# A graph layer on one core: ScalarE's roots earlier in its order, node rows rectified with the bias alone, VectorE scaling and adding the bias row by row

## The diff under test

In the node loop ScalarE rectifies `x - mean` with a bias only, in place of scaling by the inverse deviation too; VectorE computes the negated mean right behind the statistics, and later multiplies each row by the inverse deviation and adds `bp` in one operation per row, where it had added `bp` to 8 rows at a time. ScalarE takes the third and fourth chunk of a block behind the root of the following loop pass. In the edge step ScalarE runs the roots right behind the evacuated sums, the exponentials ahead of the turned targets, and the second half of the rectified rows at the end of the step.

```diff
             def nodes_relu(d, c):
-                act.wait_ge(d_rs, d + 1)
-                par = d % 2
+                act.wait_ge(d_mean, d + 1)
                 for t in range(8 * c, 8 * c + 8):
                     ins = act.activation(DO[d % DR][:, t, :], DX[d % DR][:, t, :], ACT.Relu,
-                                         bias=dnm[par][:, t:t + 1], scale=drs[par][:, t:t + 1])
+                                         bias=dnm[d % 2][:, t:t + 1])
                 ins.then_inc(d_relued, 1)
...
             for i in range(-2, NB):
                 nodes_roots(i)
-                relus_next = i + 2 < NB
-                if relus_next:
+                if -1 <= i < NB - 1:
+                    nodes_relu(i + 1, 2)
+                    nodes_relu(i + 1, 3)
+                if i + 2 < NB:
                     nodes_relu(i + 2, 0)
                 if i >= 0:
                     turned_chunk(i, 0)
                     turned_chunk(i, 1)
-                if relus_next:
+                if i + 2 < NB:
                     nodes_relu(i + 2, 1)
...
-                if relus_next:
-                    nodes_relu(i + 2, 2)
-                    nodes_relu(i + 2, 3)
...
                     turned_sums(s)
-                if whole or s + 3 < B:
-                    relus(s + 3, 1 - par, 1)
                 if whole or s > -3:
                     roots(s, par, whole)
                     if nxt:
                         for h in range(2):
                             turned_ends(b, h)
+                if whole or 0 <= s + 1 < B:
+                    exps(s + 1)
                 if whole or s >= 1:
                     turned(s - 1)
-                if whole or 0 <= s + 1 < B:
-                    exps(s + 1)
                 if nxt and (whole or s > -3):
                     for h in range(2):
                         queries(b, h)
                 if whole or s >= 1:
                     mlp(s - 1)
+                if whole or s + 3 < B:
+                    relus(s + 3, 1 - par, 1)
...
             def nodes_bias(d):
                 for c in range(NCH):
                     dve.wait_ge(d_relued, NCH * d + c + 1)
-                    o = DO[d % DR][:, 8 * c:8 * c + 8, :]
-                    ins = dve.tensor_tensor(o, o, rows(bp_b[:, :], 8), ALU.add)
+                    for t in range(8 * c, 8 * c + 8):
+                        o = DO[d % DR][:, t, :]
+                        ins = dve.scalar_tensor_tensor(o, o, drs[d % 2][:, t:t + 1], bp_b[:, :],
+                                                       ALU.mult, ALU.add)
                 ins.then_inc(d_biased, 1)
...
             def nodes_statistics(d):
                 dve.wait_ge(d_in[d % DR], 32 * (d // DR + 1))
                 if d:
-                    dve.wait_ge(d_rs, d)
+                    dve.wait_ge(d_mean, d)
...
                 ins.then_inc(d_xstats, 1)
+                dve.wait_ge(d_xstats, d + 1)
+                if d >= 2:
+                    dve.wait_ge(d_relued, NCH * (d - 1))
+                dve.tensor_scalar(dnm[d % 2][:, :], dstats[:, 0:NT, 1], -1.0, None, ALU.mult)\
+                   .then_inc(d_mean, 1)
...
                 dve.reciprocal(drs[par][:, :], dsd[:, :]).then_inc(d_inv, 1)
                 dve.wait_ge(d_inv, i + 3)
-                if i + 2 < NB:
-                    dve.scalar_tensor_tensor(dnm[par][:, :], dstats[:, 0:NT, 1], -1.0,
-                                             drs[par][:, 0:NT], ALU.mult, ALU.mult)\
-                       .then_inc(d_rs, 1)
```

More of the change, by code:

```diff
@@ L207, in gnn_layer @@
         d_biased = sem("d_biased")
-        d_sd, d_rs, d_inv = sem("d_sd"), sem("d_rs"), sem("d_inv")
+        d_sd, d_mean, d_inv = sem("d_sd"), sem("d_mean"), sem("d_inv")
         z2_ready = [sem(f"z2_ready{c}") for c in range(NCH)]
```

## The computation

```python
h = jnp.maximum(_layernorm(x, axis=-1), 0.0)
# graph layer on h, with residual h:
n1 = _layernorm(h, ln1_g, ln1_b)
q, k, v = n1 @ Wq + bq, n1 @ Wk + bk, n1 @ Wv + bv      # 2 heads of 64
e = edge_attr @ We
alpha = jnp.sum(q[tgt] * (k[src] + e), axis=-1) / math.sqrt(C)
a = segment_softmax(alpha, tgt)
agg = segment_sum(a * (v[src] + e), tgt)
out = agg @ Wp + bp + h
o = _layernorm(out, ln2_g, ln2_b)
o = jax.nn.gelu(o @ W1 + b1, approximate=False) @ W2 + b2
return x + o + out
```

## Where the time went without the edit

| what | value |
|---|---|
| median of 3 runs | 1732.11 us (1728.81 to 1732.56) |
| the profiled execution | 1727.94 us, span 1726.2 us |
| mean granted clock of TensorE | 0.85 |
| busy: TensorE, VectorE, ScalarE, GpSimd | 1221.0, 1249.9, 1210.6, 1266.2 us |
| one node iteration (reciprocal to reciprocal, 412.57 to 434.73) | 22.16 us |
| one edge step (evacuation of sums, 1200.36 to 1220.98) | 20.62 us |
| VectorE waiting for the node roots, whole kernel | 127.2 us in 26 waits |
| VectorE waiting for the exponentials, whole kernel | 93.6 us in 49 waits |
| ScalarE waiting for the transposed sums | 104.2 us in 49 waits |

### Its profile

How to read it: one execution, slowest core, us unless ns; L and a number is a source line. 1 busy time by engine, 2 the same in 40 slices (tenths; PEclk the granted TensorE clock), 3 DMA queues, 4 the chain that set the end, 5 groups by cost and what they waited for, 6 DMA issues and landing times.

```text
span 1726.2 us, 26136 instructions
## 1 busy us (share of the span) xinstructions
PE 1221.0 (71%) x6932; PEld 971.9 (56%) x6932; DVE 1249.9 (72%) x3986; ACT 1210.6 (70%) x2805; POOL 1266.2 (73%) x1287
## 2 busy tenths in 40 slices
PE   0177666677766676888787878787787777877851
PEld 0044444444444455777676767676676666766740
DVE  2566665666666546788888888888888888888853
ACT  0477887777788756677777777777777777777640
POOL 4777777777777777777777776777777778754464
PEclk9987878888888788788989898988989988888985
DMA  2535555544555434444444444344333333333221
GB/s 56 124 102 145 148 146 148 143 123 138 138 148 147 139 106 122 115 132 140 127 127 128 128 134 147 123 132 128 118 120 117 116 121 117 120 122 108 72 95 29
DMA packets 105173, 210.94 MB, mean 122 GB/s; under 512 B 29226, under 2 KB 41487, under 8 KB 101987
## 3 DMA queue, kind: packets, MB, share of 16 engines
q1 hardware_dynamic: 56296, 136.41, 25.4%
q0 software_dynamic: 48816, 73.87, 16.4%
HBM read 110.55 MB, written 103.51 MB: 124 GB/s over the span
## 4 chain that ended last, share of the span: by engine, by line
PE 36%; ACT 30%; DVE 23%; issue 7%; SPq 2%; DMA 1%; POOL 1%; DVEq 1%; ACTq 0%; POOLq 0%
PE tp L583 14%; ACT DO L807 8%; DVE rec L1266 7%; ACT aug_d L879 5%; DVE xst L1119 4%; ACT L863 3%; ACT L887 3%; PE hid_ps L599 3%; DVE hid L1246 3%; PE k_ps L599 3%; PE v_ps L607 2%; PE res_ps L607 2%; PE tp L724 2%; ACT L816 2%; ACT z2eT L899 2%
## 5 line engine op out<-in xcount | busy, mean ns | idle before, releaser
L524 POOL DMA_INDIRECT out<-G,scati x392 | 424.8, 1084 | 121.7 <-issue 118.4
L485 POOL DMA_INDIRECT G<-in_x,srci x392 | 387.6, 989 | 138.1 <-issue 119.1
L485 POOL DMA_INDIRECT G<-in_x,dstg x392 | 392.5, 1001 | 119.5 <-issue 119.5
L807 ACT ACTIVATE DO<-DX,dnm,drs 128x64 f32<-128x64 f32 x800 | 272.4, 428 | 21.3 <-DVE dnm L1082 21.3
L583 PE MATMUL tp<-ident,z 128*128 128x128 f32 x400 | 81.8, 358 | 198.4 <-DVE z L1088 198.4
L583 PEld LDWEIGHTS tp<-ident,z 128*128 128x128 f32 x400 | 67.9, 191 | 239.0 <-DVE z L1088 173.1
L583 PE MATMUL tp<-ident,aug_d 128*65 128x128 f32 x392 | 91.4, 376 | 78.6 <-ACT aug_d L887 78.4
L724 PE MATMUL tp<-ident,rec 128*128 128x128 f32 x196 | 39.7, 333 | 121.6 <-DVE rec L1266 121.6
L734 PEld LDWEIGHTS res_ps<-wp,DO 128*128 128x128 f32 x784 | 114.9, 230 | 17.4 <-ACT DO L909 14.9
L734 PE MATMUL res_ps<-wp,DO 128*128 128x64 f32 x784 | 118.4, 316 | 0.9
L1266 DVE TENSOR_TENSOR_SCAN rec<-factors,hid 128x1024 f32<-128x1024 f32 x49 | 112.4, 2295 | 7.2 <-DVE hid L1258 1.8
(11 more groups left out here) (279 smaller groups left out, 3361.9 us busy)
## 6 DMA issues: line engine op xcount, KB each, us to landing
states<-rec SPq DMA_DIRECT2D x49, 528.0 KB
ends<-G POOLq DMA_DIRECT2D x49, 512.0 KB
X<-ends SPq DMA_DIRECT2D x49, 512.0 KB
DX<-in_x SPq DMA_DIRECT2D x48, 512.0 KB, 7.0
out<-OUTS SPq DMA_DIRECT2D x96, 256.0 KB
XD<-ends SPq DMA_DIRECT2D x49, 256.0 KB, 2.7
edge_rows<-OUTE SPq DMA_DIRECT2D x49, 256.0 KB
G<-edge_rows POOLq DMA_DIRECT2D x49, 256.0 KB
```

The costliest lines, as they stand in the source:

```text
L485: pool.indirect_dma_start(G[g][:, t, :], None, x, bass.IndirectOffsetOnAxis(ap=table[:, j:j + 1], axis=0))\
L524: pool.indirect_dma_start(out, bass.IndirectOffsetOnAxis(ap=scati[:, j:j + 1], axis=0), G[g][:, t, :], None, bounds_check=last_row, oob_is ...
L807: ins = act.activation(DO[d % DR][:, t, :], DX[d % DR][:, t, :], ACT.Relu, bias=dnm[par][:, t:t + 1], scale=drs[par][:, t:t + 1])
```

## Timing with the edit

The edit saved 2.3% of the run time.

| | before | after |
|---|---|---|
| median time | 1731.42 us (4 runs) | 1690.43 us (4 runs) |
| ratio | | 0.9769, 95% interval 0.975 to 0.9788 |
| span of the profiled execution | 1726.2 us | 1692.3 us |
| last root of the nodes on ScalarE | 637.20 us | 546.50 us |
| first rectified edge rows on ScalarE | 652.76 us | 562.15 us |

The account below looks back on a forecast made before the run. Two serial loops, 25 node iterations of about 22.2 us and then 49 edge steps of about 20.6 us, were taken to set the end. Sum: 1732 - 70 (nodes) + 43 (edges) = 1705 us, range 1672 to 1745.

Parts of the forecast that it names:

- The cost of a row operation: Node loop, VectorE: scaling a contiguous row and adding the bias takes an estimated 0.20 us, 6.4 us for 32.
- ScalarE's rows: Node loop, ScalarE: rectifying with the bias alone makes 32 rows cost about 2.8 us less.
- The node term: Node loop: an iteration of about 22.2 us falls to 19 to 19.5, saving about 2.8 us, 70 in all.
- The edge term: Edge steps: about 1 us gained, means wait about 2 us for rectified rows; net 0.9 us more each, 43 in all.
- The sum: Whole kernel: node saving and edge loss added to the time before, 1732 - 70 + 43 = 1705 us.
- The rival: VectorE's row operations keep 0.25 us, its iteration is 21 us, nodes give only 25, time about 1750; slower given 0.28.

## Afterwards

### Why the prediction was right on the time and missed the limit that sets it

Predicted were 1705 us (1672 to 1745), faster; measured were 1690.43.

**What made the kernel faster.** The main cause is the node stage. Rectifying with the bias alone, and two chunks moved from ahead of the root to behind it, ended it 90.7 us earlier (last square root of the nodes on ScalarE at 546.50 instead of 637.20). The cheaper rows alone, with no new order, gave 53.5 of them and a time of 1683.80 us in one run, beside 1726.14 before. The rest was given back in two places: the edge steps' new order made that stage 41.4 us longer, and GpSimd's queue of indirect gathers and scatters took over as the limit, so that of the 49.2 us by which the compute engines finished earlier only 33.9 reached the span of the profiled execution.

**The cost of a row operation: right.** For VectorE's new operation, which scales a row and adds the bias, 0.20 us was estimated; the nearest row was a strided pair with a pace of 0.25, and nothing measured led from the one to the other. Measured were 6.50 us for 32, 0.203 each.

**ScalarE's rows: right.** A rectified row with bias and scale had a mean of 428 ns, with the bias alone 334. By the Trainium skill, *ScalarE: Activation LUTs*, section "What ACT_TABLE_LOAD costs", an activation with a pointer bias takes about 280 ns and 0.833 ns an element, and a further pointer operand adds about 93 ns: worked out for 64 elements, 333 and 426 ns as an estimate. The traces agree, with 334 and 428.

**The node term: mechanism right, size off.** What the shorter node stage gives was put at 70 us and measured 90.7. An iteration of 19 to 19.5 us was expected, and the mean after is (530.13 - 178.27) / 18 = 19.5. What was wrong is the iteration before: the one that was read, 22.16 us, was the shortest of its kind. The roots of the trace before stand 22.1, 23.0, 23.5, 23.7 and 23.8 us apart in turn, a mean of (620.38 - 180.12) / 19 = 23.2. TensorE's granted clock differs between them. Two neighbouring stretches from root to root (us, busy us of PE, PEld, DVE, ACT and POOL, clock, DMA share, GB/s):

```profile
412.17:434.31 22.14, 14.90 (x68) 10.07 (x68) 14.66 (x46) 18.23 (x43) 16.75 (x19) 0.89 0.53 147
434.31:457.32 23.01, 15.77 (x68) 10.38 (x68) 14.61 (x46) 18.22 (x43) 17.73 (x19) 0.80 0.52 139
```

VectorE and ScalarE do the same work in both; TensorE works longer at the lower clock. ScalarE was taken to go nearly without rest; it was busy for 18.23 of the 22.14 us and waited 3.0 us for TensorE's results, so the clock reaches the loop. After the change the mean granted clock of the node stage is higher, 0.93 instead of 0.82, and an iteration still follows it:

```profile
178.27:196.55 18.28, 13.87 (x68) 8.89 (x68) 18.18 (x74) 15.16 (x44) 14.02 (x16) 1.00 0.63 169
158.30:178.27 19.97, 15.56 (x68) 9.66 (x68) 18.52 (x75) 15.28 (x44) 15.39 (x17) 0.91 0.57 157
```

How much of the 90.7 us is the higher clock's no run separates.

**The edge term: size right, mechanism not.** The edge steps' new order was to gain about 1 us a step, and to lose about 2 because the second half of the rectified rows stands behind the GELU, the means wait for it and the factors come after it: 43 us in all. With that order alone the kernel took 1771.61 us instead of 1729.75, 41.9 more, and VectorE waited 103.5 us at the means in 47 waits. But that wait did not lengthen the step. Where TensorE's mean granted clock over a step was 0.92, a step took 20.34 us in the new order and 20.33 in the old, with 2.2 us at the means in the new one: the wait for the exponentials fell there from 1.95 to 0.34 us and that for the root's column from 0.37 to nothing, twice the gain that was put in. The loss came in the steps with a lower clock, 38 of 43 in the new order and 12 of 43 in the old. They were more, and each cost more: with the clock at 0.77 a step of the new order took 21.95 us, one of the old at 0.75 to 0.77 took 21.01. ScalarE waited 2.5 us for the first transposes in such a step of the new order instead of 0.8 at 0.92, and VectorE again 2.0 us for the exponentials. Over the edge stage of the whole change the clock fell from 0.87 to 0.81. The forecast had no term for the clock, so it is luck that this term came out; why the order lowers the clock stays open. Two buffers for the means removed the wait at the means and not the loss (1080.8 instead of 1081.5 us from the last node root to the last edge sum, in one run), since the scan then waited for the factors behind the same rows.

**The sum: the step that failed.** It added what the nodes give to what the edges take, with the two loops of the compute engines named as what sets the end. With the measured terms that sum is 1731.42 - 90.6 + 41.4 = 1682.2; the time was 1690.43, 8 us more, and in the two profiled executions the difference is 15 us (49.2 - 33.9). GpSimd's queue does not appear in the sum. Before the change it had waited for edge rows for 57.0 us; after it, not at all. Three runs show it: with the node part alone, the edge step's order left as before, the edges were done 40.6 us before those of the whole change, yet the time was 1686.41 us; with one of eight scatters left out of that kernel it was 1639.97, and the compute engines set the end; and in the trace of the whole change the chain of the end is 73% GpSimd and 23% its issue. That the time came out near the forecast is in good part luck: the node term was 20 us too small, the limit that was left out took 8 to 15 us, and the edge term came out by way of a clock that was not in it.

**The rival: not borne out.** Had the row operations kept the strided pace of 0.25 us, about 1750 was expected; they took 0.203.

### What to carry to other kernels

Before a saving on the compute engines is summed, add up the busy time and the issue gaps of the engine that only moves data: a queue at 73% busy with 0.3 us ahead of each transfer can be full, and the time for which it waits for results is the most that the others can give. A new wait is not yet a cost: the 2.2 us at the means stood in the steps that were as short as before too. Compare steps at the same granted clock before a wait is blamed, and see what an order does to the clock. And take a mean over several periods of a loop, not one, when its periods differ.

### What the runs showed of the hardware

An indirect transfer that GpSimd begins while VectorE's scan over two operands runs takes longer than the usual 0.94 us of a gather. GpSimd, then VectorE, in the trace of the whole change:

```profile
721.96 0.97 POOL L485 DMA_INDIRECT G<-in_x,srci  x1 [0.30 <-issue]
723.24 2.97 POOL L485 DMA_INDIRECT G<-in_x,srci  x1 [0.30 <-issue]
726.51 0.94 POOL L485 DMA_INDIRECT G<-in_x,srci  x1 [0.30 <-issue]
...
723.16 2.29 DVE L1267 TENSOR_TENSOR_SCAN rec<-factors,hid 128x1024 f32<-128x1024 f32 x1 [0.24 <-ACT factors L867]
```

The gather that began 0.08 us after the scan took 2.97 us and ended 0.76 us after it. In this trace 49 transfers began during a scan, and 48 of them took 1.4 to 3.0 us. The 34 that were under way when a scan began took at most 1.1, and none of the other 1096 took over 1.5. The Trainium skill, *SBUF — State Buffer*, section "Who interferes with whom", says that a VectorE instruction with two inputs in SBUF contends with a GpSimd instruction that reads SBUF; the trace agrees, by coincidence in time. No run took the scan away from the gathers.

The gathers were busy for 780.1 us before, 781.4 with the cheaper rows alone, 791.1 with the node part alone, 786.4 with the edge order alone and 800.1 with both, and with both the scatters began 23.3 us later. So the queue that had become the limit had also become longer. That a shorter node stage does this, by leaving more gathers to run beside edge steps, is not shown: with the cheaper rows alone that stage was 53.5 us shorter and the gathers hardly changed.
